# A fused token tower on Trainium2: a third PSUM bank for the row maxima of the second attention, and a single bank for everything else

## The diff under test

In the second attention the maxima rotate over three banks (mx0, mx1, B) instead of two, and the scores still over three (sc0, sc1, T). All 24 other uses of a bank in an item, spread over A and B before, go to A. The four tables of the second attention, and its opening list START, place their work at other blocks. The tables, the banks and the opening list of the first attention are changed too, without a change in the number of banks for its blocks. The arithmetic and the instructions of an item stay the same.

```diff
@@ -40,7 +40,7 @@
 PRODUCTS = ((0, 0), (0, 1), (1, 0))
 PARTS = dict(q=(0, 0, 1), k=(0, 1, 0))
 NPROB = 16
-EXTRA = {False: None, True: 'sc'}
+EXTRA = {False: None, True: 'both'}
 
 
 def have(m):
@@ -60,51 +60,51 @@
     return j % 2 * 2 + j // 2
 
 
-BANKS = {False: dict(x="A", m="T", q0="B", k0="A", ct1="B", o0="B", o1="T", wo="T", q1="T", k1="B", ct0="B", v0="A", v1="A", t0="T", t1="B", wq="T", wk="A", wv="A", pl="T"),
-         True: dict(x="B", m="B", q0="A", k0="B", ct1="A", o0="A", o1="B", wo="A", q1="A", k1="B", ct0="B", v0="A", v1="B", t0="A", t1="A", wq="B", wk="A", wv="A", pl="A")}
+BANKS = {False: dict(x="A", m="T", q0="B", k0="A", ct1="B", o0="B", o1="T", wo="A", q1="T", k1="B", ct0="A", v0="A", v1="A", t0="A", t1="B", wq="A", wk="T", wv="B", pl="T"),
+         True: dict(x="A", m="A", q0="A", k0="A", ct1="A", o0="A", o1="A", wo="A", q1="A", k1="A", ct0="A", v0="A", v1="A", t0="A", t1="A", wq="A", wk="A", wv="A", pl="A")}
...
-    PE="""0:pv/-1/3.0,m/0/1 2:x/-1/3 3:q1_/1/0,q1/1/0,v0_/1/0 4:v0/1/0,ct1/-1/0 5:m/0/2,o0_/-1/0,o0/-1/0,o1_/-1/0,o1/-1/0
...
+    PE="""0:pv/-1/3.0,m/0/1 1:x/-1/3 2:q1_/1/0,q1/1/0 4:v0_/1/0,ct1/-1/0,v0/1/0 5:m/0/2,o0_/-1/0,o0/-1/0,o1_/-1/0,o1/-1/0
...
 SECOND = dict(
-    PE="""1:pv/-1/3.3 3:m/0/1,q0_/1/0 5:q0/1/0 7:x/-1/3 9:pv/0/0.0 11:pv/0/0.1 12:k0_/1/0 14:k0/1/0 15:ct1/-1/0 17:pv/0/0.2
-    18:pv/0/0.3 20:o0_/-1/0,m/0/2 22:o0/-1/0 23:o1_/-1/0 24:pv/0/1.0 26:o1/-1/0,wv_/1/0 28:pv/0/1.1 29:wv/1/0,k1_/1/0
-    31:k1/1/0 32:q1_/1/0,q1/1/0 34:pv/0/1.2 36:x/0/0 37:pv/0/1.3 39:m/0/3 40:pv/0/2.0 42:wq_/2/0,wq/2/0,v0_/1/0 44:x/0/1
-    45:v0/1/0 47:pv/0/2.1,pv/0/2.2 49:pv/0/2.3 51:wo_/0/0 52:wo/0/0,v1_/1/0 53:v1/1/0,t0/2/0 54:pv/0/3.0 56:m/1/0,t1/2/0
-    57:x/0/2 59:pv/0/3.1 61:wk_/2/0,wk/2/0,ct0/0/0 63:pv/0/3.2""",
-    DVE="""3:m/0/1 9:x/-1/3 12:q0/1/0 18:k0/1/0 20:m/0/2 22:o0/-1/0 26:o1/-1/0 29:wv/1/0 32:k1/1/0 36:x/0/0 39:m/0/3 40:q1/1/0
-    42:wq/2/0 45:x/0/1 46:v0/1/0 52:wo/0/0 53:v1/1/0 55:m/1/0 59:x/0/2 61:wk/2/0""",
-    ACT="""2:pv/-1/3.3 9:q0/1/0,pv/0/0.0 10:pv/0/0.1 12:pv/0/0.2 14:k0/1/0 16:ct1/-1/0 20:pv/0/0.3 23:pv/0/1.0 29:pv/0/1.1
-    30:k1/1/0 31:pv/0/1.2 37:pv/0/1.3 38:q1/1/0,pv/0/2.0 41:pv/0/2.1 47:pv/0/2.2 50:pv/0/2.3 52:pv/0/3.0 54:t0/2/0
-    56:pv/0/3.1,t1/2/0 57:pv/0/3.2 63:ct0/0/0""",
-    POOL="""4:cs/-1/3 7:uv/1/0 13:mh/0/2 15:uk/2/0 21:mh/0/3 29:vc/0/3 35:uo/0/0 36:uq/2/0 38:wsv/1/0 39:wsq/2/0,cs/0/0 40:mh/1/0
-    41:vc/1/0 44:vc/1/1,vc/1/2 48:cs/0/1 50:wso/0/0 52:mh/1/1 57:rb/0/0,cs/0/2 59:wsk/2/0""",
-    SP="""2:sr/0/3 4:md/0/1 5:prep/2/0 13:sw/1/0,sr/1/0 19:md/0/2 27:rs/0/0 35:st/-1/0 38:md/0/3,sw/1/1 43:sr/1/1 47:md/1/0
-    48:sr/1/2""",
+    PE="""1:q0_/1/0 4:q0/1/0 5:pv/-1/3.3 6:m/0/1 8:k0_/1/0,k0/1/0,pv/0/0.0 11:wv_/1/0,wv/1/0,pv/0/0.1 13:k1_/1/0
+    16:k1/1/0,pv/0/0.2 19:x/-1/3 20:pv/0/0.3 21:v0_/1/0,v0/1/0 23:pv/0/1.0,m/0/2 26:v1_/1/0,v1/1/0 28:pv/0/1.1 29:q1_/1/0
+    32:q1/1/0,pv/0/1.2 35:x/0/0 37:t0/2/0,pv/0/1.3 38:m/0/3 40:wk_/2/0,wk/2/0 41:pv/0/2.0,wq_/2/0,wq/2/0
+    44:ct1/-1/0,pv/0/2.1 46:t1/2/0,pv/0/2.2 48:o0_/-1/0,o0/-1/0 51:o1_/-1/0,o1/-1/0 54:x/0/1,pv/0/2.3 55:m/1/0
+    58:wo_/0/0,wo/0/0 59:pv/0/3.0 62:x/0/2,pv/0/3.1 63:ct0/0/0,pv/0/3.2""",
+    DVE="""4:q0/1/0 5:m/0/1 8:k0/1/0 10:wv/1/0 16:k1/1/0 18:x/-1/3 21:v0/1/0 23:m/0/2 26:v1/1/0 32:q1/1/0 34:x/0/0 37:m/0/3
+    39:wk/2/0 41:wq/2/0 48:o0/-1/0 51:o1/-1/0 53:x/0/1 55:m/1/0 59:wo/0/0 60:x/0/2""",
+    ACT="""3:q0/1/0 5:pv/-1/3.3 7:k0/1/0 9:pv/0/0.0 13:pv/0/0.1 15:k1/1/0 19:pv/0/0.2 20:pv/0/0.3,pv/0/1.0 27:pv/0/1.1
+    31:pv/0/1.2,q1/1/0 37:t0/2/0 38:pv/0/1.3 41:pv/0/2.0 43:ct1/-1/0 44:pv/0/2.1 45:t1/2/0 49:pv/0/2.2 57:pv/0/2.3
+    60:pv/0/3.0 63:pv/0/3.1,ct0/0/0,pv/0/3.2""",
+    POOL="""2:vc/0/3 3:uv/1/0 9:wsv/1/0 12:uk/2/0 14:mh/0/2 18:vc/1/0 19:mh/0/3 20:cs/-1/3 26:cs/0/0,uq/2/0 40:uo/0/0,wsq/2/0
+    42:mh/1/0 44:wsk/2/0 46:vc/1/1,cs/0/1 49:wso/0/0 55:cs/0/2 56:rb/0/0 62:mh/1/1,vc/1/2""",
+    SP="""4:md/0/1 5:sr/0/3 6:sw/1/0 13:sr/1/0 17:prep/2/0 29:md/0/2,md/0/3 32:sw/1/1 41:sr/1/1 42:st/-1/0,rs/0/0 46:sr/1/2
+    49:md/1/0""",
 )
 START = {
...
-    True: """-1:prep/0/0,gm/0/0,g/0/0,t0/0/0,t1/0/0,uq/0/0,uk/0/0,uv/0/0,wq_/0/0,wq/0/0,wk_/0/0,wk/0/0,wsq/0/0
...
+    True: """-1:gm/0/0,g/0/0,uq/0/0,t0/0/0,uk/0/0,prep/0/0,wsq/0/0,t1/0/0,wq_/0/0,wq/0/0,wk_/0/0,wsk/0/0,wk/0/0
+    -1:q0_/0/0,uv/0/0,q0/0/0,k0_/0/0,k0/0/0,q1_/0/0,sw/0/0,sw/0/1,q1/0/0,k1_/0/0,k1/0/0,sr/0/0,wv_/0/0
...
@@ -137,8 +137,8 @@
         self.blocks = 16 if second else 4
         self.steps = self.blocks // 4
         self.bank_of = BANKS[second]
-        self.score_bank, self.score_back = turns(4 * self.blocks, 3 if EXTRA[second] == "sc" else 2)
-        self.max_bank, self.max_back = turns(4 * self.blocks, 3 if EXTRA[second] == "mx" else 2)
+        self.score_bank, self.score_back = turns(4 * self.blocks, 3 if EXTRA[second] in ("sc", "both") else 2)
+        self.max_bank, self.max_back = turns(4 * self.blocks, 3 if EXTRA[second] in ("mx", "both") else 2)
         self.work = {engine: rows(table) for engine, table in (SECOND if second else FIRST).items()}
         self.start = rows(START[second])
         self.before = {row[1:] for row in self.start}
@@ -648,8 +648,8 @@
     def attention(second, lead):
         ph = Phase(second)
         NB = ph.blocks
-        scores = sc + [bank["T"]] if EXTRA[second] == "sc" else sc
-        maxima = mx + [bank["T"]] if EXTRA[second] == "mx" else mx
+        scores = sc + [bank["T"]] if EXTRA[second] in ("sc", "both") else sc
+        maxima = mx + [bank["T" if EXTRA[second] == "mx" else "B"]] if EXTRA[second] in ("mx", "both") else mx
         pre = "f_" if second else "a_"
         fam = "f" if second else "a"
         s = {x: sem(pre + x) for x in (
```

More of the change, by code:

```diff
@@ new lines @@
+    6:pv/0/0.0,k1_/1/0 7:x/0/0 8:k1/1/0 9:m/0/3,pv/0/1.0,v1_/1/0 10:v1/1/0 11:x/0/1,pv/0/2.0,t0/2/0,m/1/0 12:t1/2/0
+    13:x/0/2,q0_/2/0,k0_/2/0,k0/2/0 14:q0/2/0 15:pl/-1/0,ct0/0/0""",
+    DVE="""0:m/0/1 1:x/-1/3 2:pns/2/0 3:q1/1/0 4:m/0/2,v0/1/0,o0/-1/0 5:o1/-1/0,lns/-1/0 7:x/0/0,lna/-1/0 8:pna/2/0,k1/1/0
+    9:m/0/3,v1/1/0 11:x/0/1,m/1/0 13:x/0/2,k0/2/0 14:pl/-1/0 15:q0/2/0""",
+    ACT="""0:pv/-1/3.0 2:q1/1/0 3:ct1/-1/0 6:pv/0/0.0 7:k1/1/0 8:hs/-1/0 9:xs/2/0,pv/0/1.0 11:pv/0/2.0,t0/2/0,t1/2/0
@@ L77 @@
+    13:k0/2/0,q0/2/0 15:ct0/0/0""",
+    POOL="""0:cs/-1/3 3:mh/0/2,vc/0/3,nm/0/0 4:mh/0/3,rb/0/0 5:hs/-1/0 8:xs/2/0,mh/1/0,cs/0/0 10:cs/0/1,vc/1/0 12:pg/3/0,vc/1/1
+    13:vc/1/2 14:mh/1/1 15:pa/3/0,cs/0/2""",
+    SP="""2:sr/0/3 3:md/0/1 6:sw/1/0,sr/1/0 7:rs/0/0 9:md/0/2,sr/1/1,prep/3/0 10:sw/1/1,md/0/3 11:s2/-1/0 12:ps/2/0,sr/1/2
+    14:md/1/0,st/-1/0""",
 )
 SECOND = dict(
-    PE="""1:pv/-1/3.3 3:m/0/1,q0_/1/0 5:q0/1/0 7:x/-1/3 9:pv/0/0.0 11:pv/0/0.1 12:k0_/1/0 14:k0/1/0 15:ct1/-1/0 17:pv/0/0.2
@@ L95 @@
     False: """-1:prep/0/0,sl/0/0,sk/0/0,pg/0/0,sk/0/1,sa/0/0,pa/0/0,ps/0/0,pns/0/0,nm/-2/0,sd/0/0,pna/0/0,xs/0/0
[L96 to L99, removed]
@@ L100 @@
-    -1:q0_/1/0,q0/1/0,k0_/1/0,k0/1/0,sw/1/0,prep/2/0,pg/2/0,pa/2/0,sg/0/0,sh/0/0""",
-    True: """-1:prep/0/0,gm/0/0,g/0/0,t0/0/0,t1/0/0,uq/0/0,uk/0/0,uv/0/0,wq_/0/0,wq/0/0,wk_/0/0,wk/0/0,wsq/0/0
-    -1:wsk/0/0,q0_/0/0,q0/0/0,k0_/0/0,k0/0/0,sw/0/0,q1_/0/0,q1/0/0,k1_/0/0,k1/0/0,sw/0/1,sr/0/0,sr/0/1
-    -1:prep/1/0,wv_/0/0,wv/0/0,wsv/0/0,v0_/0/0,v0/0/0,v1_/0/0,v1/0/0,vc/0/0,vc/0/1,vc/0/2,sr/0/2,uq/1/0
-    -1:uk/1/0,gz/0/0,M/0/0.0,M/0/0.1,M/0/0.2,M/0/0.3,M/0/0.4,M/0/0.5,M/0/0.6,M/0/0.7,M/0/0.8,M/0/0.9
@@ L105 @@
-    -1:M/0/0.10,M/0/0.11,M/0/0.12,M/0/0.13,M/0/0.14,M/0/0.15,mh/0/0,M/0/1.0,M/0/1.1,M/0/1.2,M/0/1.3,t0/1/0
-    -1:M/0/1.4,M/0/1.5,M/0/1.6,M/0/1.7,t1/1/0,m/0/0,md/0/0,M/0/1.8,M/0/1.9,M/0/1.10,M/0/1.11,wq_/1/0,wq/1/0
-    -1:M/0/1.12,M/0/1.13,M/0/1.14,M/0/1.15,mh/0/1,wk_/1/0,wk/1/0,wsq/1/0,wsk/1/0""",
+    -1:sb/0/0,sm/0/0,prep/1/0,sn/0/0,pg/1/0,t0/0/0,t1/0/0,sq/0/0,q0_/0/0,q0/0/0,sq/0/1,k0_/0/0,sw/0/0
+    -1:sw/0/1,k0/0/0,q1_/0/0,q1/0/0,k1_/0/0,sr/0/0,k1/0/0,sr/0/1,sq/0/2,v0_/0/0,ps/1/0,v0/0/0,v1_/0/0
@@ new lines @@
+    -1:v1/0/0,pa/1/0,vc/0/0,vc/0/1,vc/0/2,sr/0/2,sf/0/0,sz/0/0,prep/2/0,pns/1/0,nm/-1/0,pna/1/0,M/0/0.0
+    -1:M/0/0.1,M/0/0.2,M/0/0.3,xs/1/0,M/0/1.0,M/0/1.1,M/0/1.2,pg/2/0,t0/1/0,sw/1/0,M/0/1.3,t1/1/0,q0_/1/0
+    -1:q0/1/0,k0_/1/0,m/0/0,md/0/0,mh/0/0,mh/0/1,pa/2/0,k0/1/0,sg/0/0,sh/0/0""",
+    True: """-1:gm/0/0,g/0/0,uq/0/0,t0/0/0,uk/0/0,prep/0/0,wsq/0/0,t1/0/0,wq_/0/0,wq/0/0,wk_/0/0,wsk/0/0,wk/0/0
+    -1:q0_/0/0,uv/0/0,q0/0/0,k0_/0/0,k0/0/0,q1_/0/0,sw/0/0,sw/0/1,q1/0/0,k1_/0/0,k1/0/0,sr/0/0,wv_/0/0
@@ new lines @@
+    -1:prep/1/0,wv/0/0,v0_/0/0,v0/0/0,wsv/0/0,v1_/0/0,v1/0/0,vc/0/0,vc/0/1,sr/0/1,sr/0/2,uq/1/0,uk/1/0
+    -1:gz/0/0,M/0/0.0,M/0/0.1,M/0/0.2,M/0/0.3,vc/0/2,t0/1/0,M/0/0.4,M/0/0.5,M/0/0.6,M/0/0.7,M/0/0.8,mh/0/0
+    -1:M/0/0.9,M/0/0.10,M/0/0.11,M/0/0.12,M/0/0.13,M/0/0.14,M/0/0.15,md/0/0,M/0/1.0,M/0/1.1,M/0/1.2,M/0/1.3
+    -1:M/0/1.4,M/0/1.5,M/0/1.6,M/0/1.7,M/0/1.8,t1/1/0,M/0/1.9,M/0/1.10,m/0/0,wq_/1/0,M/0/1.11,M/0/1.12
```

(1 more changed line is left out.)

## The computation

```python
def _svd_moe(x, Wm, U, S, V, b, idx, gates):
    main = jnp.einsum('bsd,od->bso', x, Wm)
    Ug, Sg, Vg = (U[idx], S[idx], V[idx])
    xv = jnp.einsum('bsd,bkrd->bksr', x, Vg)
    xvs = xv * Sg[:, :, None, :]
    eo = jnp.einsum('bksr,bkor->bkso', xvs, Ug)
    expert = jnp.einsum('bkso,bk->bso', eo, gates)
    return main + expert + b
...
q = _svd_moe(hidden_states, qWm, qU, qS, qV, qb, top_idx, gates) * SCALE
k = _svd_moe(hidden_states, kWm, kU, kS, kV, kb, top_idx, gates)
v = _svd_moe(hidden_states, vWm, vU, vS, vV, vb, top_idx, gates)
q, k, v = (shp(q), shp(k), shp(v))          # 16 heads of 16, 16 batch rows of 512 tokens
attn = jax.nn.softmax(jnp.einsum('bhsd,bhtd->bhst', q, k), axis=-1)
ctx = jnp.einsum('bhst,bhtd->bhsd', attn, v)
ctx = ctx.transpose(0, 2, 1, 3).reshape(B, S, D)
out = _svd_moe(ctx, oWm, oU, oS, oV, ob, top_idx, gates)
```

## Where the time went without the edit

| | us |
|---|---|
| median of 3 runs (lowest to highest) | 1652.5 (1648.42 to 1653.64) |
| profiled execution, its own time | 1652.99 |
| span of its profile | 1651.2 |
| PE (TensorE matmuls) busy | 1422.7 (86%) |
| DVE (VectorE) busy | 1284.8 (78%) |
| ACT (ScalarE) busy | 1106.1 (67%) |
| POOL (GpSimd) busy | 855.8 (52%) |

### Profiler output for the unedited kernel

One profiled execution on the slowest core, in us unless ns is written; L12 is line 12 of the kernel. 1 busy time (PEld: TensorE's weight loads), 2 busy tenths in 40 slices (PEclk: granted clock), 3 DMA queues, 4 the chain that ended last, 5 costly groups with the idle time before them and its releaser, 6 DMA issues.

```text
span 1651.2 us, 42681 instructions
## 1 busy us (share of the span) xinstructions
PE 1422.7 (86%) x12695; PEld 658.4 (40%) x12695; DVE 1284.8 (78%) x2494; ACT 1106.1 (67%) x1749; POOL 855.8 (52%) x1726
## 2 busy tenths in 40 slices
PE   3387877877878786379999999999999999999997
PEld 2154555545555454222333333333333333333332
DVE  5577777777777774378898988898899889888982
ACT  2355555555555564118887888788788878887886
POOL 5367666666666663533454545455444545454422
PEclk9689889999999997569999999999999999999999
DMA  6446555554555541122223322222232223222211
GB/s 174 125 140 201 169 172 164 174 167 153 172 163 163 189 149 63 39 90 84 88 63 94 103 65 85 83 86 80 83 96 86 61 93 99 67 87 84 75 50 39
DMA packets 176823, 182.35 MB, mean 110 GB/s; under 512 B 25281, under 2 KB 168553, under 8 KB 176753
## 3 DMA queue, kind: packets, MB, share of 16 engines
q1 hardware_dynamic: 173680, 173.07, 33.8%
q0 software_dynamic: 3072, 8.39, 1.8%
HBM read 96.20 MB, written 83.89 MB: 109 GB/s over the span
## 4 chain that ended last, share of the span: by engine, by line
PE 46%; POOL 4%; issue 3%; DVE 2%; ACT 1%; DMA 1%; SPq 1%; POOLq 0%; DVEq 0%; ACTq 0%
PE ctxp L778 13%; PE sc L713 9%; PE mx L723 5%; PE bankT L713 3%; PE bankA L853 3%; PE bankB L853 3%; PE bankB L836 2%; PE bankA L865 2%; PE bankA L836 2%; PE bankB L796 2%; DVE mf L962 1%; PE bankA L821 1%; POOL wh_v L1133 1%; DMA qstack<-q_stack 1%; POOL uc_q L1091 1%
## 5 line engine op out<-in xcount | busy, mean ns | idle before, releaser
L962 DVE TENSOR_REDUCE mf<-mx 128x1 f32<-128x512 f32 x1024 | 662.0, 683 | 85.2 <-PE mx L723 72.9
L896 ACT ACTIVATE prob<-sc,unfit_f 128x512 f32<-128x512 f32 x688 | 453.6, 695 | 116.0 <-PE sc L713 113.7
L723 PE MATMUL mx<-kstack,qstack 56*128 56x512 f16 x1024 | 356.8, 392 | 9.3 <-DVE mf L962 4.9
L778 PE MATMUL ctxp<-prob,vp 128*32 128x512 f32 x2048 | 269.2, 604 | 0.0
L896 ACT ACTIVATE prob<-bankT,unfit_f 128x512 f32<-128x512 f32 x336 | 231.9, 690 | 27.6 <-PE bankT L713 26.2
L713 PE MATMUL sc<-qstack,kstack 58*128 58x512 f16 x688 | 245.1, 385 | 1.3 <-ACT prob L896 1.2
L896 ACT ACTIVATE prob<-sc,unfit_a 128x512 f32<-128x512 f32 x256 | 166.2, 691 | 84.4 <-PE sc L715 84.0
L964 DVE TENSOR_REDUCE mf<-mx 128x4 f32<-128x512 f32 x256 | 168.6, 680 | 55.9 <-PE mx L725 53.6
L1113 POOL TENSOR_SCALAR msmall<-mf 128x16 f32<-128x16 f32 x128 | 32.6, 255 | 328.0 <-DVE mf L962 305.6
L715 PE MATMUL sc<-qstack,kstack 58*128 58x128 f16 x1024 | 100.4, 231 | 82.4 <-issue 61.8
L1075 POOL COPY vp<-vs 128x64 f32<-128x64 f32 x512 | 94.7, 236 | 95.6 <-DVE vs L997 94.2
(11 more groups left out here) (298 smaller groups left out, 2550.7 us busy)
## 6 DMA issues: line engine op xcount, KB each, us to landing
kstack<-k_stack SPq DMA_DIRECT2D x256, 96.0 KB, 2.3
qstack<-q_stack SPq DMA_DIRECT2D x256, 96.0 KB, 2.3
q_stack<-part_q SPq DMA_DIRECT2D x64, 256.0 KB, 2.2
k_stack<-part_k SPq DMA_DIRECT2D x64, 256.0 KB, 2.4
res<-h_rows SPq DMA_DIRECT2D x32, 512.0 KB, 4.0
pe_t<-in_c_pe SPq DMA_DIRECT2D x16, 512.0 KB, 5.3
h_rows<-emb_t SPq DMA_DIRECT2D x16, 512.0 KB, 4.5
q_stack<-part_q SPq DMA_DIRECT2D x64, 128.0 KB, 2.1
```

The costliest lines, as they stand in the source:

```text
L723: return mm(to[:], qstack[rows, g, jj, t * P:(t + 1) * P], kstack[rows, g, jj, :], start=True, stop=True)
L778: last = mm(ctxp[32 * j:32 * j + 32, :], vp[:, step, h, :], prob[:, at + j, :], start=(step == 0), stop=(step == ph.steps - 1))
L896: nc.scalar.activation(prob[:, at, :], scores[ph.score_bank[g * NB + k]][:], ACT.Exp, scale=unfit[fam][:, 0:1]).then_inc(s["exp_done"], 1)
L962: ins = nc.vector.tensor_reduce(to[:, j, t:t + 1], maxima[ph.max_bank[g * NB + k]][:], AX.X, ALU.max, negate=True)
```

## On the chip

The edit cost 1.4% of the run time.

The changed kernel takes 1675.87 us (1670.39 to 1680.63, 4 runs) against 1651.55 us before: a ratio of 1.0143, 95% interval 1.0126 to 1.0161. It is slower, by about 24 us. Its profiled execution took 1680.63 us, with a span of 1678.8 us.

The account below looks back on a forecast made before the run. The prediction took no engine for a hard limit in the second attention, but hand-overs between TensorE, VectorE and ScalarE. It summed 1652 - 34 (third bank) + 14 (single bank A) = 1632 us, with a range of 1600 to 1676.

Parts of the forecast that it names:

- the changed tables of the first attention count as nothing: First attention: its changed tables were counted as nothing in the sum, 0 us.
- the third bank of maxima: Second attention: a third bank lets TensorE run one block of 683 ns further ahead, gaining some 34 us over 16 items.
- the single bank A: Second attention: 24 uses of bank A in an item give back 0.9 us an item, 14 us.
- Half of VectorE's waits for maxima should go: Second attention: about half of VectorE's 45.8 us idle on maxima goes, 23 us in 600, or 2.1 us an item.
- One bank for 24 uses should make TensorE stand: Second attention: if a reader is a block or two behind, TensorE and its scores stand, 0.9 us an item.
- the other side: Second attention: each of 24 uses costs TensorE 0.15 us more, 58 us against 34 gained: 1676 us; slower had chance 0.29.
- The chance of 0.60 for faster: Whole kernel: chance 0.60 of being faster by over 0.3%, with 0.11 within 0.3% and 0.29 slower.

## Looking back

### Why the prediction was wrong

**The main cause was a place that the prediction set to nothing.** The forecast was 1632 us, 20 us less than before; the kernel took 24 us more. The step that failed is one sentence, given without a reason: the changed tables of the first attention count as nothing. They cost more than the whole change: the first attention reached its end 36 us later (722.1 against 686.0 us). With the first attention's tables and banks put back as they were, and the second attention as changed, the kernel took 1637.1 us against 1653.08 before, where the whole change took 1675.87 against 1651.55. The two changed kernels differ in the first attention alone, and by 38.8 us.

**The mechanism is one late entry.** Each engine works through a table of its own, by blocks of an item. The new table of the DMA queue issues the store of the embedded rows at block 12 of an item instead of 6. GpSimd's gather for the next item overwrites the tile that this store reads, so it waited 2.1 us an item (25.7 us in 12 items). Behind the gather, in GpSimd's program order, stood the split of the maxima, and TensorE waited 2.4 us an item for it (31.0 us in 13 items; 5.0 before). With nothing but that one store back at block 6, the changed kernel took 1639.66 us, 36 us less; TensorE's wait for the split fell to 9.0 us and an item from 40.95 to 38.0 us. With the gather back at block 9 too it took 1635.97 us and 37.5 us an item, though the further 4 us aren't clear of the spread. These runs rule out the order of the other engines, the new banks and the new opening list of the first attention as causes: all were still in. With the store left late and the gather moved behind the split instead, TensorE's wait for the split fell to 5.3 us as well, but the kernel took 1764.25 us: the gathered rows came too late, and other work behind them in GpSimd's order held up TensorE by 91.3 us in 520.

The Trainium skill, page "PSUM — Partial Sum Buffer", section "Engine vs sequencer instructions", states that the queues of ScalarE, VectorE and GpSimd are strictly first in, first out. The trace agrees: the split that TensorE needed, 0.9 us of work, ended at 388.66 us behind 2.04 us of waiting for a store that it has nothing to do with, 4.9 us of gathers and a copy of 1.46 us.

**The clock moved with it.** The granted clock of TensorE, as a mean from 100 to 620 us, was 0.92 of 2.4 GHz before, 0.85 with the change, 0.91 with the store moved back and 0.92 with both. So the lower clock was no cause from outside. Of the 3.0 us that the store cost an item, 1.7 are TensorE's wait for the split itself (31.0 less 9.0, over 13). How the other 1.3 divide between the clock and waits further on isn't settled.

**The second attention: the direction was right, the sizes partly.** The prediction took 34 us for the third bank of maxima and gave back 14 for the single bank A, net 20. From first to last score the change gained 17.3 us (897.1 to 879.8); with the opening and the end it was 8.5. Point by point:

- Half of VectorE's waits for maxima should go, and be time gained. They went from 45.8 to 21.1 us in 600 us, as forecast. But the idle time ahead of VectorE's other operations rose from 9.9 to 38.0 us in the same stretch: VectorE now waits for them instead of for maxima. Its total idle time in 600 us fell by 3.6 us only (63.4 to 59.8), so most of the saved waits were not saved time. The single bank A doesn't explain the new waits: in the two kernels with the changed tables and two banks of maxima which run at a slower pace, they were the same with one bank for the other uses and with two (113.1 and 112.9 us in 600). That the new order of the tables makes them is likely, but no run has the third bank without that order.
- One bank for 24 uses should make TensorE stand, by 0.9 us an item. TensorE does stand: in 600 us its loads of weights, which overlap matmuls, waited 47.8 us for readouts of bank A, and its matmuls 9.9 us, 0.9 us an item; the kernel before had no such row in its list. Whether that is what the bank cost at this pace, no run isolates. In the kernels with two banks of maxima, where an item takes 66.7 us instead of 55.0, one bank against two cost 0.7 us in all 16 items.
- The opening had no term. In the same pair of kernels, one bank against two cost 11.2 us there (62.7 against 51.5 us), once, before the first score: the projections follow each other with no scores between them, and TensorE's matmuls waited 12.3 us for readouts of the bank, against 3.5 with two. The third bank of maxima took 4.3 us off (62.7 to 58.4), and the change as a whole added 6.2 to the opening.
- The third bank and the new tables belong together. With the new tables kept and the third bank taken away, the kernel took 1828.73 us, 192 us more than with it. TensorE waited 137.7 us in 600 to load for maxima. The number can't be read as the worth of a third bank for the old tables, whose gain by it wasn't measured; it is what the new tables lose without it.

**The range and the other side.** The range ended at 1676, on the measured time, by luck: its argument was that 24 uses of bank A each cost TensorE 0.15 us more, which would have made the second attention slower, and it ran 17.3 us faster. The chance of 0.60 for faster rested on the second attention alone, and there the direction held: with that change alone the kernel took 1637.1 us, where 1632 was forecast. That the two are so close is in part luck too. Of the 16 us gained only 9 are in the second attention and its opening; 7 are an earlier end of the unchanged first attention, which the forecast had no term for and which stays unexplained.

The Trainium skill, page "Perfetto Trace Analysis", section "Identifying the Most-Contended Engine", says that the busy share of matmuls is no good measure of how near TensorE is to its limit. The trace agrees: TensorE showed 297 us busy of 300 before and 294 after, in a second attention that ran faster.

### What to carry to other kernels

When every engine follows a fitted table of its own, a change of the tables is a change of every stage that they describe: compare each stage that the diff touches, even where its resources stay the same, and look in each engine's order for a long wait or a long issue ahead of something that the critical engine needs. A store that must leave a tile before the next gather fills it should go out as early as its data allow. A buffer added here, with new tables, moved most of the waits that it served, so price it by the total idle time of the engine, not by one wait, and price the loss of a buffer in the opening too, where uses come back to back.

### What the runs showed of the hardware that I had not expected

- Four indirect gathers of 128 rows each take GpSimd 0.94 to 1.10 us each with 0.3 us between them, 4.9 us in all, in which its program goes no further.
- The granted clock of TensorE moved with the place of two entries of other engines: 0.85 with a stall of TensorE of 2.4 us an item, 0.92 with both entries back (0.7 us an item), both between 1.2 and 2.4 GHz as a mean over the stretch. TensorE's busy time an item (520 us divided by the time of an item) was 32.4 us in the changed kernel (411.29 over 12.7 items) and 30.5 with both entries moved back (422.34 over 13.87), for the same matmuls.
- The size of a wait in the list doesn't tell its worth: the matmuls for the scores of the first attention waited 60.8 us for reductions in the changed kernel, 70.9 with the store moved and 61.4 with both moved, while the time fell by 36 and 40 us. The wait that made the difference was half as long (31.0 us) and ended once in each item.
